# Attention passes as straight code, and a light branch that works a chunk ahead

### Which function is being tuned?

```python
x = x + _L0_xattn_ref(_layernorm(x), ctx_1024, mask, Wq, Wkv, Wo)     # softmax(q k^T / 8) v, then Wo
x = x + _L0_ffn_ref(_layernorm(x), routing_token, ...)

# inside _L0_ffn_ref
light_out = feedforward(x, gamma_l, w1_l, b1_l, w2_l, b2_l)          # rmsnorm, 512 -> 256, gelu, -> 512
s = jnp.einsum('bnd,d->bn', x, routing_token)
scores = coor_descent(s, 50, 576, 1.0)                               # 50 rounds of logsumexp and relu
selected_scores, selected_indices = jax.lax.top_k(scores, 512)       # 512 of 1024 tokens of each batch
routed = jnp.take_along_axis(x, selected_indices[..., None], axis=1)
routed_out = feedforward(routed, gamma_h, w1_h, b1_h, w2_h, b2_h)    # 512 -> 2048, gelu, -> 512
heavy_out = jnp.zeros_like(x).at[batch_range, selected_indices].set(routed_out * weight)
return light_out + heavy_out
```

### What was edited?

All five loops of `attend` (one an engine) become Python loops, so that the eight passes are written out. In `project_out` the splits of the attention output run two chunks ahead, and their loads four. In `light_and_route` TensorE does a chunk's results one chunk later, between the transposes of the next chunk, with four result banks and two banks for the transposes in place of two and four; the loads of the chunks have two buffers, the high and low halves of the GELU output too, and the routing steps have a fixed place in each chunk. The ranking of batch 1 moves to `heavy`. That stage gets two of its small loads from the stage before, has the rows to rank in two buffers in place of one large one, and turns the next batch one slice later.

```diff
-            with again(nc, sp, B * HALVES) as it:
+            for it in range(B * HALVES):
...
-            with again(nc, pe, B * HALVES) as it:
+            for it in range(B * HALVES):
...
 def project_out
+            load_o(2)
+            load_o(3)
...
-                    load_o(c + 2)
                     load_x(c + 2)
+                if c + 4 < LCHUNKS:
+                    load_o(c + 4)
                 store_z(c)
...
-                if 1 <= c < LCHUNKS - 1:
-                    split_hi(c + 1)
+                if c + 2 < LCHUNKS:
+                    split_hi(c + 2)
...
-                if 1 <= c < LCHUNKS - 1:
-                    split_lo(c + 1)
+                if c + 2 < LCHUNKS:
+                    split_lo(c + 2)
...
 def light_and_route
-        TB, TBS, MB, YB = 0, 4, 4, 6
+        TB, MB, YB = 0, 2, 4
...
+            pool.wait_ge(turned, (LCHUNKS - 1) * KT)
             pool.wait_ge(slot_loaded, 16)
             for t in range(ST):
-                pool.indirect_dma_start(out=z_heavy[:, t, :], out_offset=None, in_=z_rows,
+                pool.indirect_dma_start(out=z[:, 0, t, :], out_offset=None, in_=z_rows,
...
+            def before_turned(c):
+                if c < BASES:
+                    rounds = len(rounds_of(c))
+                    step(2)
+                    hidden_lo(c - 1, 1)
+                    add_y(c - 2, 2)
+                    step(2)
+                    add_y(c - 2, 3)
+                    step(3)
+                    hidden_lo(c, 0)
+                    step(rounds - 7)
+                else:
+                    ranks_here = 2 if c == BASES + 1 else 0
+                    if c == BASES:
+                        step()
+                    hidden_lo(c - 1, 1)
+                    add_y(c - 2, 2)
+                    step(ranks_here)
+                    add_y(c - 2, 3)
+                    step(ranks_here)
+                    if c < LCHUNKS:
+                        hidden_lo(c, 0)
+
+            def after_turned(c):
+                if c < LCHUNKS:
+                    turned_lo(c + 1, 0)
+                    turned_lo(c + 1, 1)
+                add_y(c - 1, 0)
+                if c < BASES:
+                    step()
+                if c < LCHUNKS:
+                    turned_lo(c + 1, 2)
+                add_y(c - 1, 1)
+                if c < LCHUNKS:
+                    turned_lo(c + 1, 3)
+                if c == BASES:
+                    step(3)
+                if c == BASES + 1:
+                    step(2)
...
             for c in range(LCHUNKS):
-                hidden(c)
-                if c + 1 < LCHUNKS:
-                    turn(c + 1)
-                result(c)
+                hidden(c, 0)
+                hidden(c, 1)
+                turn(c + 1, 0)
+                turn(c + 1, 1)
+                result(c - 1, 0)
+                turn(c + 1, 2)
+                result(c - 1, 1)
+                turn(c + 1, 3)
+                result(c - 1, 2)
+                result(c - 1, 3)
+            for t in range(TILE):
+                result(LCHUNKS - 1, t)
...
 def heavy
-        TURN_AT = (9, 10, 11, 12)
+        TURN_AT = (10, 11, 12, 13)
...
-            act.wait_ge(small_loaded, 48)
             for n in range(KT):
                 turned_hi(0, n)
...
-                if b == 0 and m < NT_B:
+                if b == 0 and m < (B - 1) * NT_B // 2:
                     rank_others(m)
```

More of the change, by code:

```diff
@@ L580, in _ @@
             chunk_hi(act, 0, 0, range(KT))
-            with again(nc, act, B * HALVES) as it:
+            for it in range(B * HALVES):
                 for c in range(CHUNKS):
@@ L649, in _ @@
             chunk_lo(dve, 0, 0, range(KT))
-            with again(nc, dve, B * HALVES) as it:
+            for it in range(B * HALVES):
                 for c in range(CHUNKS - 1):
@@ L990 @@
 LIFT = 40
-SLOTS_PER_CHUNK = ML + KT + TILE
 def rounds_of(base):
     return range(base * PER_BASE, min((base + 1) * PER_BASE, ROUNDS))
[L999 to L1016, removed]
 def rank_tile(dve, ranks, junk, row, b, t, counted, done):
@@ L1038, in rank_tile, with place_tokens @@
     return done + 2
-def place_tokens(dve, ranks, b, counted, done, added, placed):
+def place_tokens(dve, ranks, b, counted, done, added, first, placed):
     counts, rank1, rank, place = (ranks[n] for n in ("counts", "rank1", "rank", "place"))
@@ L1063, in by_token, with light_and_route @@
     return bass.IndirectOffsetOnAxis(slot[:, s, 0:1].bitcast(I32), 0)
-def light_and_route(nc, z_rows, x1, out, scores, score_row, slots, light_w, gamma, b1, b2, w1_split, w2_split,
-                    weights, ranks, slot, z_heavy, w2_arrived, consts):
+def light_and_route(nc, z_rows, x1, out, scores, score_row, slots, light_w, gamma, b1, b2, gamma_h, b1_h,
+                    w1_split, w2_split, weights, ranks, row, junk, slot, z, heavy_cols, w2_arrived, consts):
     ident = consts["ident"]
@@ L1091, in light_and_route @@
         ps = ctx.enter_context(nc.psum_tensor("d_ps", [P, 8, CH], F32))
[L1092 to L1094 removed]
+        TB, MB, YB = 0, 2, 4
+        small_loaded, b2_loaded, heavy_loaded = sem("small_loaded"), sem("b2_loaded"), sem("heavy_loaded")
         pick_made, bias_made = sem("pick_made"), sem("bias_made")
         same_made, before_made, ids_ready = (sem(n) for n in ("same_made", "before_made", "ids_ready"))
[L1097 removed]
+        z_loaded = [sem(f"z_loaded{u}") for u in range(2)]
+        turned, mid_done, y_done = (sem(n) for n in ("turned", "mid_done", "y_done"))
         z_is_hi, z_is_lo, g_done, g_is_hi, g_is_lo = (
@@ L1106, in light_and_route @@
             sem(n) for n in ("chosen_cut", "chosen_done", "sel_done", "minus_done", "weight_done"))
-        row_out, row_in = sem("row_out"), [sem(f"row_in{b}") for b in range(2)]
+        row_out, row_in = sem("row_out"), sem("row_in")
         counted, added, placed = (sem(n) for n in ("counted", "added", "placed"))
@@ L1167, in load_z, with store_out, load_w2 @@
             def load_z(c):
-                if c:
-                    sp.wait_ge(turned, c * KT)
-                sp.dma_start(z[:, :, :], rows_of(z_rows, c)).then_inc(z_loaded, 16)
+                if c >= 2:
+                    sp.wait_ge(turned, (c - 1) * KT)
+                sp.dma_start(z[:, c % 2], rows_of(z_rows, c)).then_inc(z_loaded[c % 2], 16)
             def load_w1(n):
+                if n == KT:
+                    sp.wait_ge(placed, 1)
                 to, k = (heavy_w1_hi, heavy_w1_lo)[n // KT], n % KT
                 sp.dma_start(f32(to[:, k, :]), w1_split[n // KT, :, k * FH:(k + 1) * FH]).then_inc(w1_arrived, 16)
+            def store_out(c):
+                sp.wait_ge(out_done, (c + 1) * TILE)
+                sp.dma_start(rows_of(out_rows, c), x1[:, c]).then_inc(out_stored, 16)
+            def load_w2(c):
+                sp.wait_ge(out_stored, 16 * (c + 1))
+                sp.dma_start(f32(heavy_w2[:, c].rearrange("p a m d -> p (a m d)")),
+                             w2_split[:, c].rearrange("p a m d -> p (a m d)")).then_inc(w2_arrived, 16)
             load_z(0)
@@ L1182, in _ @@
             load_z(1)
+            sp.dma_start(heavy_gamma_col[:, :], gamma_h).then_inc(heavy_loaded, 16)
+            sp.dma_start(heavy_b1_col[:, :], b1_h).then_inc(heavy_loaded, 16)
             for c in range(LCHUNKS):
[L1184 to L1189, removed]
+                if c < LCHUNKS - 1:
+                    load_w1(c if c < KT else c + 1)
                 if c + 2 < LCHUNKS:
                     load_z(c + 2)
[L1192 to L1196, removed]
+                if c >= 3:
+                    load_w2(c - 3)
+                if c >= 2:
+                    store_out(c - 2)
+            load_w1(KT)
+            for c in range(LCHUNKS - 2, LCHUNKS):
+                load_w2(c - 1)
+                store_out(c)
+            load_w2(LCHUNKS - 1)
             sp.wait_ge(w1_arrived, 16 * 2 * KT)
+            sp.wait_ge(heavy_loaded, 32)
         @block.scalar
@@ L1217, in exponent @@
                 act.activation(e[:, :], above[:, :], ACT.Exp).then_inc(exped, 1)
[L1219 to L1230, removed]
             exponent(0)
@@ L1240, in _ @@
             for c in range(LCHUNKS):
[L1241 to L1245, removed]
-                    if c + 1 < LCHUNKS:
[L1247 to L1250, removed]
+                hidden(c, 0)
+                turned_hi(c + 1, 0)
+                turned_hi(c + 1, 1)
+                if c < BASES:
+                    act.wait_ge(levelled, rounds_of(c)[-1] + 1)
+                    act.activation(lg[:, :], level[:, :], ACT.Ln, scale=float(2 ** LIFT)).then_inc(logged, 1)
+                turned_hi(c + 1, 2)
+                turned_hi(c + 1, 3)
+                if c + 1 < BASES:
+                    exponent(c + 1)
+                if c + 1 == BASES:
+                    act.wait_ge(chosen_cut, 1)
+                    act.activation(chosen[:, :], above[:, :], ACT.Exp).then_inc(chosen_done, 1)
```

(149 more changed lines are left out.)

84 lines of the change are left out of this document (29 added, 55 removed).

### What does the profiler show before the change?

How to read it: one execution, slowest core, us unless ns; L and a number is a source line. 1 busy time by engine, 2 the same in 40 slices (tenths; PEclk the granted TensorE clock), 3 DMA queues, 4 the chain that set the end, 5 groups by cost and what they waited for, 6 DMA issues and landing times. The chain is left out here.

```text
span 2817.3 us, 50194 instructions
## 1 busy us (share of the span) xinstructions
PE 2523.3 (90%) x15584; PEld 2225.8 (79%) x15584; DVE 2024.0 (72%) x3859; ACT 1769.0 (63%) x3173; POOL 547.4 (19%) x676
## 2 busy tenths in 40 slices
PE   2799999999999999999999999999946575799998
PEld 2689889988988998898899889889935454588886
DVE  5589779978978997897899789689934476442232
ACT  3478768867876886787788588678834441111110
POOL 0013203221320232132023113212200001121110
PEclk7899999999999999999999999999968787899999
DMA  8421222132121213212131222303155254401100
GB/s 316 159 74 47 50 76 95 39 105 75 51 64 59 95 40 103 77 49 87 38 96 43 96 83 48 112 9 102 38 186 175 99 194 158 146 16 45 45 31 15
DMA packets 143363, 242.06 MB, mean 86 GB/s; under 512 B 33122, under 2 KB 69506, under 8 KB 138372
## 3 DMA queue, kind: packets, MB, share of 16 engines
q1 hardware_dynamic: 128980, 202.05, 22.4%
q0 software_dynamic: 9280, 22.07, 2.8%
q10 hardware_dynamic: 4848, 14.70, 1.3%
HBM read 177.77 MB, written 61.00 MB: 85 GB/s over the span
## 5 line engine op out<-in xcount | busy, mean ns | idle before, releaser
L633 DVE TENSOR_TENSOR b_ptlo<-b_ps,b_pthi 128x512 fp32r<-128x512 f32 x1024 | 661.0, 686 | 74.4 <-ACT b_pthi L566 66.7
L566 ACT ACTIVATE b_pthi<-b_ps 128x512 fp32r<-128x512 f32 x1024 | 596.3, 598 | 144.6 <-PE b_ps L730 116.9
L730 PE MATMUL b_ps<-ident,b_probs 128*128 128x128 f32 x4096 | 592.9, 273 | 9.3 <-DVE b_ptlo L633 7.2
L745 PE MATMUL b_ps<-b_pthi,b_vs 128*128 128x256 f32 x2048 | 586.4, 312 | 5.4 <-DVE b_ptlo L633 5.4
L555 ACT ACTIVATE b_probs<-b_probs,b_lowest 128x1024 f32<-128x1024 f32 x512 | 584.9, 1143 | 9.7 <-DVE b_lowest L620 9.7
L745 PE MATMUL b_ps<-b_ptlo,b_vs 128*128 128x256 f32 x2048 | 520.8, 280 | 0.0
L730 PEld LDWEIGHTS b_ps<-ident,b_probs 128*128 128x128 f32 x4096 | 473.8, 140 | 49.7 <-DVE b_ptlo L633 15.4
L745 PEld LDWEIGHTS b_ps<-b_pthi,b_vs 128*128 128x128 f32 x2048 | 386.1, 189 | 14.8 <-DVE b_ptlo L633 8.7
L745 PEld LDWEIGHTS b_ps<-b_ptlo,b_vs 128*128 128x128 f32 x2048 | 388.2, 190 | 5.2
L620 DVE CUSTOM_DVE_ANT_0 b_probs<-b_ps,b_mask_add,b_lowest 128x1024 f32<-128x1024 f32 x256 | 327.6, 1280 | 38.0 <-DVE b_lowest L620 35.7
L710 PE MATMUL b_ps<-b_ks,b_qhi 128*128 128x512 f32 x1024 | 330.0, 403 | 8.6 <-DVE b_lowest L620 8.6
(11 more groups left out here) (179 smaller groups left out, 3633.0 us busy)
## 6 DMA issues: line engine op xcount, KB each, us to landing
raw<-ctxT SPq DMA_DIRECT2D x18, 1024.0 KB, 5.8
b_mask_in<-mask SPq DMA_DIRECT2D x64, 256.0 KB, 3.7
b_raw<-ctxT SPq DMA_DIRECT2D x16, 1024.0 KB, 6.6
w_hi_heads<-w_split SPq DMA_DIRECT2D x8, 1536.0 KB, 8.4
w_lo_heads<-w_split SPq DMA_DIRECT2D x8, 1536.0 KB, 12.1
a_xin<-x SPq DMA_DIRECT2D x8, 1024.0 KB, 7.0
xnT<-a_xt ACTq DMA_DIRECT2D x8, 1024.0 KB, 4.2
b_raw<-xnT SPq DMA_DIRECT2D x8, 1024.0 KB, 6.5
```

The costliest lines, as they stand in the source:

```text
L566: act.activation(pthi[:, g % RING, :], ps[:, TB + g % TBANKS, :], ACT.Copy).then_inc(pt_hi, 1)
L633: dve.tensor_tensor(ptlo[:, g % RING, :], ps[:, TB + g % TBANKS, :], f32(pthi[:, g % RING, :]), ALU.subtract).then_inc(pt_lo, 1)
L730: last = pe.transpose(ps[:, TB + g % TBANKS, m * NB + nt * P:m * NB + (nt + 1) * P], probs[:, j % 2 * NT + nt, col:col + P], ident[:, :])
L745: last = pe.matmul(ps[:, OB, 0:NB], vs[:, 2 * d + m, j % HALF, :], pt[:, v % RING, m * NB:(m + 1) * NB], start=(d == 0 and m == 0 and pt i ...
```

### How long did it take before?

| | us |
|---|---|
| time, median of 3 runs (2806.3 to 2815.65) | 2809.75 |
| the profiled execution's own time | 2818.93 |
| its span | 2817.3 |
| TensorE busy (matmul) | 2523.3 (90%) |
| VectorE busy | 2024.0 (72%) |
| ScalarE busy | 1769.0 (63%) |
| GpSimd busy | 547.4 (19%) |

### Faster or slower?

Change in run time: -4.3%.

The kernel after takes 2691.62 us (median of 4 runs, 2689.64 to 2694.96) against 2812.7 us before (median of 4 runs too, one more than in the table above, 2806.3 to 2816.92): a ratio of 0.9573, with a 95% interval of 0.955 to 0.9596, or 121 us less. The prediction was 2700 us.

What follows compares the result with a forecast made beforehand. TensorE was taken to bound the attention and heavy branch and starve in the two stages between. Terms of -30, -45, -35, -5 and +5 gave 2810 - 110 = 2700 us, 8 in 10 between 2655 and 2750.

Steps and rivals of the forecast that it cites:

- Output projection: In six of output projection's eight chunks, splits two ahead remove a 6 us wait and keep clock up: -45 us.
- Light branch: Light branch: four banks and later results take bank waits off TensorE; VectorE sets 17 us a chunk: -35 us.
- Into the heavy branch: Start of heavy branch: small loads come earlier, -5 us; first gather of chosen tokens may show, +5 us.
- Attention: Attention loops: straight code gives back about 25 us of TensorE's back-edge idle, plus low clock after gaps: -30 us.
- The way to the other side: Heavy-branch ranks compete with GELU splits, code comes late: 1 us at 128 attention blocks gives 2828 us; slower 0.03.

### Why was the prediction right?

The direction and the size were right: 110 us were forecast and 121 measured, with the time inside the range. The main cause of the outcome is that TensorE no longer waits for splits in the output projection: with that stage's change alone the kernel took 2754.04 us against 2808.61, 55 us, where the whole change gave 121. The light branch with the way into the heavy one gave 28 us alone (2780.56), the attention's straight code 26 (2782.69). These three make some 110 us, and the 11 us up to 121 are within the intervals and not explained.

*Output projection, forecast 45 us less: right in mechanism, mis-sized.* The forecast was that splitting the attention output two chunks ahead removes a wait of 6 us in each of six chunks and keeps the clock up, for 12 us a chunk. Measured: 11.1 us a chunk (88.89 / 8), and the stage fell from 141.58 to 88.89 us, 52.7 us less. The 12 us a chunk was about 1 us too long: TensorE was busy in 88.88 of 88.89 us. The granted clock of the stage rose from 0.84 to 0.98. The first four matmuls behind each wait of 6 us had taken 2.08 us, and 1.07 later in the chunk, the lower and the higher of the two levels (1.2 and 2.4 GHz). So the wait had cost twice: of the 52.7 us, 37.0 are idle time that is gone, and 15.7 are the same 384 matmuls in less time (104.53 to 88.88 us busy). The Trainium skill's page "TensorE: Matmul & The Clock Gate", in its Part 1 on the clock gate, says that an array left idle falls to 1.2 GHz and must be busy again to regain 2.4; the two traces agree.

*Light branch, forecast 35 us less: right in size, and in mechanism as far as it was taken apart.* The forecast was that the result banks stop holding TensorE and that VectorE's serial routing sets a floor of 17 us a chunk. The stage fell from 184.43 to 149.18 us, and TensorE's waits of 38.7 us for VectorE's additions, which free the banks, are gone. Chunks with routing are 17.3 us apart, and in three of them TensorE now waits 3.2 to 3.4 us for the split of the turned tokens that VectorE does behind the last round. Not separated is the move of one batch's ranking to the heavy branch, which took VectorE's work in the stage from 114.83 to 104.34 us: the longest of the 38.7 us of waits before, 15.5 us, stood beside the ranking, where VectorE itself waited 7.7 us for the row of scores, a cost that the forecast put down to the banks; after, that wait is 1.6 us, and the longest of TensorE's, 6.5 us, still stands beside the ranking.

*Into the heavy branch, forecast 5 less and 5 more: the second half mis-sized.* The small loads, now a stage earlier, took 6.9 us off the time from the first transposes to the first hidden product (13.1 to 6.2 us). The gather of the first chosen tokens, which the forecast put at 5 us, cost 9.5: TensorE stands 15.33 us there where it stood 5.85. The place of the tokens is known only 17.8 us, one chunk, before the light branch's last matmul, and the scatter, the slot load and the gather behind it take 33.1 us.

*Attention, forecast 30 us less: about right in size, and the reason was only half of it.* The step that failed is that the 30.7 us without a releaser ahead of the passes are TensorE's back edge and straight code gives back about 25 of them. With TensorE's loop alone written out, that wait was gone and the kernel gained only 5 us (2803.6): 19.8 us of waits for VectorE's key splits took its place, up from 1.6. With the other four loops written out and TensorE's kept it gained 10 us (2798.48). Only all five together gave 26 (interval 23 to 34 us, clear of the other two). TensorE's loop close and the slower supply of chunks inside the other engines' loops lay side by side, and the profile named the one that ended last. Nor is TensorE's close the cost where it is cheap: with two passes in each loop body the three closes left cost TensorE 0.8 us in all, and yet the kernel gained some 6 us, not clear of none, since TensorE waited 15.7 us for key splits, over half of them behind those three closes. The instruction count, 50194 before and 43269 with the attention alone written out, shows how much the loops carried besides the work.

The Trainium skill's page "Runtime: NRT & Kernel Launch", under "Instruction fetch mechanics", says that a taken branch to code outside the fetched window holds the engine until that page is there, and gives this as one reason to unroll. The traces agree with a late load of TensorE's instructions (the last section has the numbers), though no kernel moved such a load alone. The page doesn't explain why that load came in time at one close of before, which cost 1.68 us where the six others cost 4.4 to 5.1.

The trace pair said 42.7 us for the attention, and the timed runs 26. The profiled execution of before was longer (2818.93 us) than each of its timed runs. The waits at the loop closes differ between executions of the same attention code: 30.7 us in that one, 9.7 and 16.7 in the two kernels that changed only later stages. A single trace sizes such a wait badly, and that the forecast's 30, worked out from such a trace and one cause, came near the 26 of five loops together was partly luck.

*The way to the other side,* ranks in the heavy branch crowding its GELU splits and late code at each attention block, did not happen: the heavy branch took 376.58 and 377.00 us, and in the attention after, waits without a releaser total 0.2 us.

### What carries over to other kernels?

Where TensorE waits for an operand split in every chunk, put the split behind one more chunk's work and look at the clock as well as the gap: here 37 us of gaps (70.8 less the 33.7 of the first) and slow matmuls behind them were worth 55. A wait at a loop's end that names no releaser may be hiding another engine's lateness; take the loop away on all engines at once, and time it in several executions, before its size is believed. And when a stage gets shorter, look for the chain of small transfers that used to end beside it: it ends after it now.

### What did the runs show of the hardware that was not expected?

The cost of a loop close on TensorE is no constant: 4.4 to 5.1 us at six closes and 1.68 at one in one execution of before, 9.7 and 16.7 us in all in two other executions of the same attention code, 0.8 us for three closes of a body twice as long.

What goes with a long close can be read from the DMA queue q8, which carries instructions in loads of 16 KB. It is taken to be TensorE's, since its count follows that engine's loop alone: 139 or 140 loads with the loop kept, 132 with two passes in its body, 123 with it written out, whatever the other engines' loops do. In before, the last matmul ahead of the first close, a long one, ends at 338.03 us, and that ahead of the fifth, the short one, at 1314.57. These are the loads that begin in the wait behind the first (338.00 to 342.96) and in the last 2.6 us of work before the fifth (1312.00 to 1314.57):

```profile
q8 instruction: 1, 0.02, 3.0%
...
q8 instruction: 1, 0.02, 2.1%
```

At all ten closes of 4.4 us and more, in the five traces in which TensorE kept a loop, the last load begins 0.3 to 0.7 us after the pass's last matmul and takes 2.1 to 3.0 us, and the first matmul follows some 2 us behind its end. At all 19 closes of 1.7 us and less it begins 1.2 to 9.4 us before that last matmul ends. The two closes of 2.6 us lie between, with a load that begins 2.1 us before and takes 2.7 to 2.8. So a long close goes with an instruction load that starts late; that it is the cause is argued from the order in time, and what makes the load start late stays open.

After the gaps of 4.4 us and more in before the next four matmuls took 2.07 us, after the one of 1.68 us they took 1.18: the granted clock was 0.50 in the 3.0 us behind the first of them and 1.00 in the 2.75 us behind the one of 1.68. The length of the one gap does not decide it: in other traces four matmuls took 2.02 us behind a gap of 1.57, and 1.19 behind one of 3.12.
